# Adding transfers form the softmax sums' operand, and the values go two rounds behind the scores

## What was changed

Scores go first by one round more: round n does `weigh(n-2)`, then `scores(n)`, then the chunks, and there is one round more. The fp32 probabilities get buffers by group: `pfa` (two), `pfb`, `pfc`. Once a group is masked and split, GpSimd starts DMAs with `accum_op=add`, from on-chip memory to on-chip memory: `pfb` onto `pfa`, the second half of each head of `pfa` onto the first, then `pfc` onto that. ScalarE and VectorE split the result into bf16 `zsh`/`zsl`, and four matmuls per block take the sums of those. The chunks' splits get other places in ScalarE's and VectorE's order (`stations`), `raw` has three buffers instead of four, and the loads of `wo` and `wf` are cut into quarters over four rounds.

```diff
-            for j, col in SUMMED:                # five entries
-                for h in range(2):
-                    for k, probs in enumerate((ph, pl)):
-                        strip = 64 * h + 32 * k
-                        c0 = FROM[j] + h * WIDE[j] + col
-                        ins = e.matmul(pv[strip:strip + 32, 256:512], ones[:, 0:32],
-                            probs[n % 2][:, c0:c0 + 256], start=False, stop=(j == 2), ...)
+            e.wait_ge(s_zl, n + 1)
+            for h in range(2):
+                for k, sums in enumerate((zsh, zsl)):
+                    strip = 64 * h + 32 * k
+                    ins = e.matmul(pv[strip:strip + 32, 256:512], ones[:, 0:32],
+                        sums[:, 256 * h:256 * h + 256], start=False, stop=True, ...)
...
-        for n in range(NB + 1):
+        for n in range(NB + 2):
+            if n >= 2:
+                weigh(n - 2)
             if n < NB:
                 scores(n)
-            if n >= 1:
-                weigh(n - 1)
             for ev in CHUNKS[n]:
                 project(ev)
...
         def exponential(n, j):
-            if g >= 2:
-                e.wait_ge(s_p, g - 1)
+            if n >= 1 and j >= 1:
+                e.wait_ge(s_p, 3 * n - 2 + j)
+                e.wait_ge((s_za, s_zf)[j - 1], 16 * n)
+            if n >= 2 and j == 0:
+                e.wait_ge(s_zl, n - 1)
...
+        def block_sums_hi(n):                    # ScalarE, late in round n+1
+            if n >= 1:
+                e.wait_ge(s_pv, n)
+            e.wait_ge(s_zf, 16 * (n + 1))
+            ident_act(by_head(zsh), part(pfa[n % 2], 0)).then_inc(s_zh, 1)
...
+        def block_sums_lo(n):                    # VectorE
+            if n >= 1:
+                e.wait_ge(s_pv, n)
+            e.wait_ge(s_zh, n + 1)
+            sub(by_head(zsl), part(pfa[n % 2], 0), by_head(zsh)).then_inc(s_zl, 1)
...
+        def add_groups(n):                       # GpSimd
+            sums = part(pfa[n % 2], 0)
+            e.wait_ge(s_mask, 2 * n + 2)
+            e.wait_ge(s_p, 3 * n + 1)
+            e.dma_start(out=pfa[n % 2][:], in_=pfb[:], accum_op=ALU.add).then_inc(s_za, 16)
+            e.wait_ge(s_za, 16 * (n + 1))
+            e.dma_start(out=sums, in_=part(pfa[n % 2], 1), accum_op=ALU.add).then_inc(s_zb2, 16)
+            e.wait_ge(s_zb2, 16 * (n + 1))
+            e.wait_ge(s_exp, 3 * n + 3)
+            e.dma_start(out=sums, in_=by_head(pfc), accum_op=ALU.add).then_inc(s_zf, 16)
...
-        for n in range(NB + 1):                  # ScalarE; VectorE alike
-            for ev in CHUNKS[n - 1][-1:] if n >= 1 else []:
-                split_chunk(ev)
+        for n in range(NB + 2):
+            for ev in SPLIT_AT[n][0]:
+                split_chunk(ev)
+            if n >= 2:
+                cross_sums(n - 2)
             if n < NB:
                 exponential(n, 0)
                 exponential(n, 1)
+            for ev in SPLIT_AT[n][1]:
+                split_chunk(ev)
+            if n < NB:
                 probs_hi(n, 0)
...
             if n < NB:
                 exponential(n, 2)
+            for ev in SPLIT_AT[n][5]:
+                split_chunk(ev)
+            if n >= 2:
+                ctx_hi(n - 2)
+            if n < NB:
                 probs_hi(n, 2)
+            for ev in SPLIT_AT[n][6]:
+                split_chunk(ev)
+            if 1 <= n <= NB:
+                block_sums_hi(n - 1)
```

More of the change, by code:

```diff
@@ L25 @@
 LEAD = 2
-NRAW = 4
+NRAW = 3
 NEARLY_O, NEARLY_N, NEARLY_X = 5, 3, 2
@@ L32 @@
 WO_IN = NB - 10
+WF_IN = NB - 5
 NSLOT = NT + 3
@@ L47 @@
 )
-MASKED = ((128, 512, 0), (0, 128, 384))
+MASKED = ((128, 512, 0), (0, 128, 256))
 WIDE = (512, 512, 256)
 FROM = (0, 1024, 2048)
-SUMMED = ((0, 0), (0, 256), (1, 0), (1, 256), (2, 0))
 PADS = (0, 1, NP - 2, NP - 1)
@@ L83, in first_use @@
     kind, c, i = ev
-    last = NB - 10 + i + LEAD if c == NC - 1 else NB
+    last = NB - 9 + i + LEAD if c == NC - 1 else NB
     if kind == "K":
@@ L88, in first_use @@
         return min(last, 8 * c + 2 * i)
-    return 16 * c + max(0, (i - 4) // 2) + 1
+    return 16 * c + max(0, (i - 4) // 2) + 2
 def last_use(ev):
@@ L97, in last_use @@
         return 8 * c + 2 * i + 1
-    return 16 * c + 8 + min(7, i // 2) + 1
+    return 16 * c + 8 + min(7, i // 2) + 2
 def previous(ev):
@@ L145, in plan @@
 def plan():
-    chunks = spread() + [[]]
+    chunks = spread() + [[], []]
     made = {ev: k for k, r in enumerate(chunks) for ev in r}
-    weights = [[] for _ in range(NB + 1)]
-    load = [0.0] * (NB + 1)
+    weights = [[] for _ in range(NB + 2)]
+    load = [0.0] * (NB + 2)
     def put(ev, k, us):
@@ L185, with stations @@
 CHUNKS, WEIGHTS = plan()
+def stations():
+    at = [[[] for _ in PLACES] for _ in range(NB + 3)]
+    for n, r in enumerate(CHUNKS):
+        us = 3.6 if n >= 2 else 1.9
+        for ev in r:
+            us += PE_US.get(ev[0], 0.5)
+            k = next((k for k, p in enumerate(PLACES) if k and p >= us), None)
+            if ev is r[-1] and (k is None or len(r) > 2):
+                k = None
+            if k is None:
+                at[n + 1][0].append(ev)
+            else:
+                at[n][k].append(ev)
+    return at
+PLACES = (0.0, 5.6, 6.6, 7.4, 8.4, 9.0, 9.7, 10.4)
+SPLIT_AT = stations()
 PJ = {ev: n for n, ev in enumerate(FIRST + [ev for r in CHUNKS for ev in r])}
@@ L203 @@
 X_LATE = X_ORDER[4 + len(FIRST):]
[L204 to L208, removed]
+X_AT = [X_LATE[3 * n:3 * n + 3] for n in range(NB + 2)]
+O_AT = {NB - NEARLY_O + t + 1: t for t in range(NEARLY_O)}
+Q_AT = {NB - 2: 0, NB: 1}
+N_AT = {NB - NEARLY_O + t + 2: t for t in range(NEARLY_N)}
 def last_of(*kinds):
@@ L243, in build_nc @@
     mask_c = nc.inline_tensor(np.concatenate(
-        [ii >= jj, ii >= jj, ii <= jj, ii <= jj], axis=1).astype(np.float32), "mask_c").ap()
+        [ii >= jj, ii >= jj, ii <= jj], axis=1).astype(np.float32), "mask_c").ap()
     ceps_c = nc.inline_tensor(np.full((128, 1), 1e-5, np.float32), "ceps_c").ap()
@@ L266, in build_nc @@
     ident = enter(guards, "ident", [128, 128])
-    identh = enter(guards, "identh", [128, 128], BF16)
     killb = enter(guards, "killb", [128, NP])
@@ L271, in build_nc @@
     l2 = [enter(guards, f"l2_{i}", [128, 6]) for i in range(2)]
-    qs = [enter(guards, f"qs{i}", [128, 96]) for i in range(2)]
     stats = enter(guards, "stats", [128, 18])
@@ L276, in build_nc @@
     rope_sb = [enter(guards, f"rope{i}", [128, 256]) for i in range(2)]
-    mask = enter(guards, "mask", [128, 512])
+    mask = enter(guards, "mask", [128, 384])
     ones = enter(guards, "ones", [128, 64], BF16)
@@ L295, in build_nc @@
     END = VT + VR * 1024
-    TOP = END + 6144
+    PFC = END + 4096
+    ZS = PFC + 2048
+    TOP = ZS + 2048
     def at(place, name, shape, dt=F32):
@@ L310, in build_nc @@
     raw = [at(p, f"raw{i}", [128, D])
-           for i, p in enumerate((W + 12288, W + 16384, W + 20480, END))]
+           for i, p in enumerate((W + 12288, W + 16384, W + 20480))]
     wfr = at(W + 24576, "wfr", [128, 512])
@@ L317, in build_nc @@
              for k, s in enumerate(("hi", "lo"))] for j, n in enumerate(("k", "q"))] for i in range(2)]
-    pf = [at(PF + 4096 * i, f"pf{i}", [128, 1024]) for i in range(2)]
+    pfa = [at(p, f"pfa{i}", [128, 1024]) for i, p in enumerate((PF, END))]
+    pfb = at(PF + 4096, "pfb", [128, 1024])
+    pfc = at(PFC, "pfc", [128, 512])
+    zsh, zsl = [at(ZS + 1024 * i, f"zs_{s}", [128, 512], BF16) for i, s in enumerate(("hi", "lo"))]
     ph = [at(PP + 10240 * i, f"ph{i}", [128, 2560], BF16) for i in range(2)]
@@ L333, in build_nc @@
     bfb = at(VT + 24576, "bfb", [128, D])
-    junk = at(VT + 28672, "junk", [128, D], BF16)
-    xd = [at(p, f"xd{i}", [128, D]) for i, p in enumerate((END, PP + 10240))]
+    junk = at(W + 32768, "junk", [128, D], BF16)
+    xd = [at(QT + 4096 * i, f"xd{i}", [128, D]) for i in range(2)]
     tq, eq = [[at(p + q, f"{n}{i}", [128, D]) for i, p in enumerate((KQ + 8192, PF))]
@@ L339, in build_nc @@
     xtl = [at(PP + 4096 + 2048 * i, f"xtl{i}", [128, D], BF16) for i in range(2)]
+    qs = [at(VT + 30720 - 1024 + 512 * i, f"qs{i}", [128, 96]) for i in range(2)]
     ot = [at(KT + 4096 * i, f"ot{i}", [128, D]) for i in range(2)]
@@ L367, in ffn_bank, with pf_of, part, by_head @@
         return po[:, 0:256] if t == NT - 1 and a == 768 else pff[:, a:b]
+    def pf_of(n, j):
+        return pfa[n % 2] if j == 0 else (pfb, pfc)[j - 1]
+    def part(group, k):
+        return group[:].rearrange("p (h k q) -> p h k q", h=2, k=2)[:, :, k, :]
+    def by_head(sums):
+        return sums[:].rearrange("p (h q) -> p h q", h=2)
     def kslot(c, i):
@@ L407, in build_nc @@
     s_exp = sem("exp_done")
+    s_zh = sem("block_sums_hi")
     s_zx = sem("z_strips_crossed")
@@ L423, in build_nc @@
     s_zy = sem("second_heads_strips_crossed")
+    s_zl = sem("block_sums_lo")
     s_zs = sem("z_strips_added")
@@ L436, in build_nc @@
     s_xtl = sem("xt_lo")
```

(138 more changed lines are left out.)

## What the kernel has to compute

```python
# x: (2, 8192, 1024); 16 heads of 64; windows of 256 queries, keys of three windows
q = rope(x @ Wq.T + bq) / 8;  k = rope(x @ Wk.T + bk);  v = x @ Wv.T + bv
scores = where(valid, einsum('bcxhd,bcyhd->bhcxy', qc, k3), -inf)   # |query - key| <= 256
ctx = einsum('bhcxy,bcyhd->bcxhd', softmax(scores), v3)
x = layernorm(x + ctx @ Wo.T + bo)
x = layernorm(x + mx_fp6(x) @ mx_fp6(weight).T + bias)              # blocks of 32
```

## The kernel as it stood

| | before |
|---|---|
| time, median of 3 runs | 1236.41 us (1235.4 to 1239.01) |
| the profiled execution, time / span of its slowest core | 1230.88 / 1229.3 us |
| TensorE busy | 1206.4 us, 98% |
| VectorE busy | 872.7 us, 71% |
| ScalarE busy | 751.3 us, 61% |
| GpSimd busy | 31.7 us, 3% |
| DMA, q1 (hardware) and q0 (software), share of 16 engines | 23.2% and 7.1% |
| granted TensorE clock | 0.997 |

### One profiled run, no edit

One profiled execution on the slowest core, in us unless ns is written; L12 is line 12 of the kernel. 1 busy time (PEld: TensorE's weight loads), 2 busy tenths in 40 slices (PEclk: granted clock), 3 DMA queues, 4 the chain that ended last, 5 costly groups with the idle time before them and its releaser, 6 DMA issues.

```text
span 1229.3 us, 34667 instructions; the slowest of 8 cores (1224.4 to 1229.3 us)
## 1 busy us (share of the span) xinstructions
PE 1206.4 (98%) x13616; PEld 753.4 (61%) x13616; DVE 872.7 (71%) x1397; ACT 751.3 (61%) x1194; POOL 31.7 (3%) x36
## 2 busy tenths in 40 slices
PE   6999999999999999999999999999999999999998
PEld 5767656777665677766567777755555444444444
DVE  5677778767878786778777777756578766656563
ACT  4476667766667676667767667766672545443443
POOL 0000000000000000000000000001001110101000
PEclk9999999999999999999999999999999999999999
DMA  9701303120122121203221011066756554633121
GB/s 272 238 9 28 88 23 87 28 61 15 45 83 79 35 63 28 66 19 92 62 66 38 18 32 37 10 186 175 222 130 146 138 130 112 153 98 75 52 49 72
DMA packets 76466, 103.27 MB, mean 84 GB/s; under 512 B 22416, under 2 KB 56336, under 8 KB 75792
## 3 DMA queue, kind: packets, MB, share of 16 engines
q1 hardware_dynamic: 71696, 84.27, 23.2%
q0 software_dynamic: 4608, 16.78, 7.1%
HBM read 59.08 MB, written 25.17 MB: 69 GB/s over the span
## 4 chain that ended last, share of the span: by engine, by line
PE 95%; issue 1%; DVE 1%; ACT 1%; DMA 1%; SPq 0%; ACTq 0%; DVEq 0%
PE pj L513 10%; PE pj L515 10%; PE pj L514 10%; PE pv L593 9%; PE sps L569 9%; PE pj L528 5%; PE pj L529 5%; PE pj L530 5%; PE po L624 5%; PE po L626 5%; PE po L625 5%; PE pff L670 4%; PE pff L671 4%; PE pff L672 4%; PE pv L604 3%
## 5 line engine op out<-in xcount | busy, mean ns | idle before, releaser
L892 DVE TENSOR_TENSOR pl<-pf,ph 128x1024 bf16<-128x1024 f32 (+1 forms) x192 | 200.8, 1046 | 54.7 <-ACT ph L717 52.5
L717 ACT ACTIVATE ph<-pf 128x1024 bf16<-128x1024 f32 (+1 forms) x192 | 175.5, 914 | 56.8 <-DVE pf L959 46.5
L789 ACT ACTIVATE pf<-sps,killb 128x512 f32<-128x512 f32 (+2 forms) x224 | 183.5, 866 | 35.9 <-PE sps L569 32.5
L528 PE MATMUL pj<-wv_hi,xs 128*128 128x256 bf16 x592 | 161.6, 273 | 4.5 <-DVE vt L892 3.7
L530 PE MATMUL pj<-wv_hi,xs 128*128 128x256 bf16 x592 | 161.4, 273 | 0.0
L529 PE MATMUL pj<-wv_lo,xs 128*128 128x256 bf16 x592 | 161.4, 273 | 0.0
L513 PE MATMUL pj<-xs,wk_hi 128*128 128x512 bf16 x312 | 118.4, 380 | 0.0
L514 PE MATMUL pj<-xs,wk_hi 128*128 128x512 bf16 x312 | 118.3, 379 | 0.0
L515 PE MATMUL pj<-xs,wk_lo 128*128 128x512 bf16 x312 | 118.3, 379 | 0.0
L569 PE MATMUL sps<-qt,kt 64*128 64x256 bf16 (+1 forms) x2304 | 116.4, 252 | 0.0
L593 PE MATMUL pv<-ph,vt 128*32 128x256 bf16 (+1 forms) x3072 | 110.1, 256 | 0.0
(11 more groups left out here) (145 smaller groups left out, 2074.6 us busy)
## 6 DMA issues: line engine op xcount, KB each, us to landing
xst<-xt SPq DMA_DIRECT2D x20, 512.0 KB, 10.8
xr<-xq SPq DMA_DIRECT2D x16, 512.0 KB, 4.3
xr<-bob POOLq DMA_DIRECT2D x16, 512.0 KB, 5.3
z<-bfb POOLq DMA_DIRECT2D x16, 512.0 KB, 6.7
out<-ot SPq DMA_DIRECT2D x15, 512.0 KB, 2.6
raw<-wk SPq DMA_DIRECT2D x8, 512.0 KB, 5.4
raw<-wvt SPq DMA_DIRECT2D x8, 512.0 KB, 7.0
raw<-wq SPq DMA_DIRECT2D x8, 512.0 KB, 5.7
```

Source lines behind the costliest of these rows:

```text
L528: e.matmul(bank[:, 0:256], x_hi, w_hi[:, w], start=(kc == 0), stop=False)
L717: return e.activation(dst, src, AF.Identity, bias=bias, scale=1.0)
L789: ins = e.activation(dst[:, :, p0:p0 + m], src[:, :, p0:p0 + m], AF.Exp, bias=killb[:, key:key + 1], scale=1.0)
L892: sub = lambda o, a, b: e.tensor_tensor(o, a, b, op=ALU.subtract)
```

## Timing with the edit

The edit cost 8.2% of the run time.

| | before | changed |
|---|---|---|
| time, median | 1235.91 us (4 runs) | 1340.34 us (4 runs) |
| ratio | | 1.082 (95%: 1.080 to 1.084) |
| profiled execution, time / span of its slowest core | 1230.88 / 1229.3 us | 1336.1 / 1334.6 us |
| TensorE busy / idle in the span | 1206.4 / 22.9 us | 1220.9 / 113.7 us |
| granted TensorE clock of that core | 0.997 | 0.959 |

The change makes the kernel 8% slower. One of the four executions of the changed kernel (1444.04 us) fell in a slower state, with the four cores of one die at a lower granted clock, and the ratio leaves it out. The page after the change: the span, the first line of its busy times, the clock in 40 slices, the software queue, and the chain of work that ended last.

What follows compares the result with a forecast made beforehand. The prediction took TensorE to bound the rounds, busy 148.9 of 150 us. From 1236.4 us it took 28 for the sum matmuls that leave and added 5 for waits: 1213 us, between 1203 and 1243.

Steps and rivals of the forecast that it cites:

- TensorE bounds the rounds: In the rounds, TensorE is busy 148.9 of 150 us; whatever leaves its stream shortens the kernel unless something else makes it wait.
- Four of five groups of sum matmuls leave: In each block's sum matmuls on TensorE: 4 x 0.11 x 64 blocks gives 28 us less, all on the path.
- The chain takes 13 to 15 us: Three adding DMAs in a row per block: 5.3 to 6.7 us for 512 KB, an estimated 4 for each half-size one.
- The slack is near zero: Between chain end and block n+1's third exponential: ScalarE may stand one or two microseconds in many rounds; 5 us allowed.
- the term of 5 us: Allowance added to the kernel time for ScalarE's waits that reach TensorE, most of all in the last ten rounds.
- Projections behind ScalarE go through two banks: Projections behind the waiting ScalarE: with two banks, only part of its wait reaches TensorE, most in the last ten rounds.
- Strongest way to the other side: Three transfers take 17 us or more, rounds wait about 1 us on TensorE, kernel ends at 1265 us; slower: 0.19.

## Review

### Why the prediction was wrong

The prediction was 1213 us, between 1203 and 1243, faster at 0.75. The kernel took 1340.34 us against 1235.91 us. The main cause: each block now hangs three adding transfers in a row between its probabilities and its sums, and that chain lasts longer than the kernel's rounds leave for it. With the transfers and their waits left out the changed kernel took 1215.49 us; 125 us, all of the loss and more, is theirs.

- *TensorE bounds the rounds, and work that leaves its stream shortens them.* Right for the kernel before (148.9 of 150 us busy) and for the changed kernel with the transfers and their waits left out (148.4). The changed kernel isn't of that kind: in the same window of 250 to 400 us TensorE is busy 137.3 of 150 us.
- *Four of five groups of sum matmuls leave: 28 us, all of it on the path.* Right for the matmuls, too high for the kernel. Counted from each start to the next, the sum matmuls took 42.0 us before and 13.8 us with the transfers and their waits left out, 28.2 us less. But that kernel gained only 18 us (1215.49 us against 1233.61 us for the kernel before, run beside it). In the profiled executions TensorE is busy 23.4 us less, since the other matmuls took some 5 us more, and idles 8.0 us more, with 10.9 us of waits for the split of the sums, which is new. Whether that wait comes of the two added splits or of the changed order of the others wasn't tried.
- *The chain takes 13 to 15 us.* Right for a chain alone, a little low in the kernel. Where all other engines stood, such chains followed one another every 14.0 to 14.1 us. In the changed kernel it was 15.4 us from the first issue to the third landing (median; 13.4 to 25.3), and 17.7 us in the last 15 rounds.
- *The slack is near zero, ScalarE stands for one or two microseconds in many rounds, and 5 us of it cost time.* This is the step that failed: the term of 5 us stands where the runs show 125. The slack is below zero. With the transfers and their waits left out the next block's third exponential starts 13.9 us (median; 10.9 to 18.4) after the first group's split has ended, which is where the chain may begin. In the changed kernel the third transfer landed 16.4 us (median; never under 13.9) after that split, and the exponential started 16.9 us after it. So the chain was a new bound in most rounds. ScalarE waited for the last transfer to free its buffer in 46 of 64 blocks, 130.1 us in all, which is 2.8 us each: not far from the stand that was foreseen. What was far off is the price of it.
- *Projections behind ScalarE go through two banks, so only part reaches TensorE.* Wrong in what it leaves out. The chunks' splits stand behind the waiting exponential in ScalarE's and VectorE's order, and TensorE fills both banks and stops; its largest such wait was 4.4 us, and those for the splits of K chunks come to some 20 us. The larger way goes by no chunk: the split of the sums stands behind the end of the same chain, and the values waited for it 52.6 us in 18 blocks. And a stop costs more than itself: after 4.4 us of idling the granted clock was 0.50 for about 5 us, and matmuls of 256 columns came every 0.21 us instead of 0.11. Against the kernel with the transfers and their waits left out the slowest core's TensorE idles 82.8 us more (113.7 and 30.9) and is busy 37.9 us more (1220.9 and 1183.0) over the same 12,592 matmuls; the two together are the 120.7 us between the spans.
- *Strongest way to the other side: three transfers of 17 us or more, TensorE waits 1 us a round once the saving is used up, 1265 us.* The right mechanism with a threshold set too high (15.4 us was enough) and a price too low; slower had a chance of 0.19. Its number doesn't follow from its own words either: 64 rounds at 1 us on top of 1236.4 us make 1300 us, and on top of 1208 us 1272. It left out the clock and the values' wait for the sums.

What the loss hangs on, by runs: without the third transfer, with three quarters of the traffic left, the kernel took 1235.91 us. With all three at full length but the third group's buffer freed at once it took 1298.66 us. So the held buffer is 42 us, and the later end of the longer chain, for which the split of the sums waits (ScalarE stood 85.6 us there), is 63 us more. With transfers of an eighth of the size and all waits kept it took 1236.04 us; there the chain took 10.1 us (median). It isn't the traffic, at least up to block 58: the same bytes on a buffer that nobody waits for let TensorE run at 149.3 of 150 us and brought the eight cores to block 58 at 841 to 847 us, where they were at 839 to 843 us with no such transfers and at 924 to 940 us in the changed kernel. It isn't the place in GpSimd's program either: outside blocks 56 to 61 GpSimd issued the first transfer 0.6 us (median) after the first group's split, at most 2.2 us. The order of the work isn't the cause, since it stands in all of these. Whether the values' wait for the sums would vanish with the split at another place wasn't tried.

Against the kernel with the transfers and their waits left out, the last 15 rounds lose 51.6 us, as much as the 40 before them (52.8 us). TensorE idles 40.2 us in them instead of 6.9, and 33.2 us of that is the values' wait for the split of the sums. There the chain meets the loads of the output weights: between 850 and 1000 us the transfers of `wf_lo` took 9.7 us to land (median) and the loads of `xr` 11.0 us, where the latter took 6.9 in the kernel before, and GpSimd waited up to 11.5 us for a second transfer to land. The bias transfers in the same GpSimd queue add to it; without them the kernel took 1325.98 us, 14 us less. Even with transfers of an eighth of the size, or with only two, 18 to 19 us were lost in these rounds. How the rest of the 51.6 us divides between the loads' traffic and the short gaps wasn't tried.

The Trainium skill, "DMA: Bandwidth & Descriptors", section "Anatomy of one DMA — SWDGE (gpsimd) path", fits a transfer issued by GpSimd as 2.0 us and the bytes at 436 GB/s. By that the three would take an estimated 3.2 + 2.6 + 2.6 = 8.4 us. The traces agree with a fixed part of that kind (32 KB landed in 2.5 us) and not with the slope: 512 KB took 5.2 us and 256 KB 3.8 to 4.3 us where both ends are on-chip and the transfer adds. The measurement decides, and it is 14.0 us for the chain with nothing else at work and 15.4 us in the changed kernel.

### What to carry to other kernels

A new chain that runs beside the work is first held against the gap between the instruction that starts it and the first one that needs its result or its buffer, in the shortest rounds and not on average. If it doesn't fit, the loss comes in every round, with the clock on top: here the chain's end was 2.5 us later than the gap allowed, and the rounds lost 1.3 us each in the middle 40 and 3.4 us each in the last 15. Every step of a dependent chain has a part that does not shrink with the bytes: an eighth of them made this chain only 5 us of 15 shorter. And a wait put into an in-order engine delays all that stands behind it, so what must not be late (here the splits that free TensorE's banks, and the split of the sums) would go ahead of a wait that can be; that wasn't tried here.

### What the runs showed of the hardware

- Transfers that add from on-chip memory to on-chip memory: 32 KB in 2.5 to 2.6 us, 64 KB in 3.2, 256 KB in 3.8 to 4.4, 512 KB in 4.8 to 5.5 (medians of several kernels; those of the feed-forward's bias, also 512 KB, took 6.3 to 6.7). From 64 KB to 512 KB that is 448 KB in about 2 us.
- At a DMA share of 0.59 in place of 0.22, between 400 and 550 us, TensorE, VectorE and ScalarE worked nearly as fast as without that traffic (149.3 and 149.7 us of TensorE work, 123.3 and 123.4 us of VectorE's, 106.1 and 106.9 us of ScalarE's). The 40 rounds from block 8 took 525.6 to 532.1 us on the eight cores with it, 525.7 to 527.3 us without.
- What GpSimd issues waits in its program's order, whatever it belongs to. Where nobody waited for the three transfers and each chain began only after the one before, GpSimd's chains came every 17.0 us on average beside rounds of 13.2 us. That held nobody up for 58 blocks, and then one bias transfer of 512 KB behind them kept TensorE waiting for 196 us.
